# Five engine lists laid out anew in a five-layer graph network, and one result moved to another buffer

### What is the reference?

```python
def gat0(x, adj, W, a):                 # layer 0's two attentions: adj None, then adj
    h = x @ W; e = leaky_relu(f1(h)[:, :, None] + f2(h)[:, None, :], 0.2)
    e = where(adj > 0, e, -inf) if adj is not None else e
    return elu(softmax(e, axis=2) @ h)

out = relu(x @ mlp1_w + mlp1_b)                    # 32 graphs, 512 nodes, 256 features
out = elu(gat0(out, None, W_fc, a_fc)) + out       # 512 wide, no mask
out = relu(out @ mlp2_w + mlp2_b)
out = relu(elu(gat0(out, adj, W_hand, a_hand)) + out)
x = layernorm(x + out)
x = layernorm(x + attention_8_heads(x, adj, prior=adj) @ W_out.T)
x = layernorm(x + elu(attention_4_heads(x, adj)))
x = layernorm(x + elu(attention_4_heads(x, adj)))
```

### What does the change do?

All lists of steps get a new order. In TensorE's list xT.0 moves to the end of the iteration, among h.1, and mlp1.0 and mlp1.1 come ahead of heads.3, mlp1.2 and mlp1.3 behind it; xT.2 moves behind h.0.2. In VectorE's list rest1.3.1 comes ahead of T.3.0, and much of attention 1's work (divide1, residual1) behind norm.3. In ScalarE's list exps.3 comes ahead of h.1.0. o3T is a view of hpA, the buffer of attention 0's quotients, instead of xTA, with waits to match. The lists of the DMA queue and of GpSimd, rotated likewise, are left out below.

```diff
...
     "tensor": """
-        ~~heads.3.0.0 ~~heads.3.1.0 ~score.1 ~~heads_n.3.0.0 ~~heads.3.2.0 ~~heads_n.3.0.1 ~~heads_n.3.1.0
-        ~~heads_n.3.1.1 ~~heads.3.0.1 ~~heads.3.1.1 ~~heads_n.3.2.0 ~~heads.3.3.0 ~~heads_n.3.2.1
-        ~~heads.3.2.1 ~~heads.3.3.1 ~~heads_n.3.3.0 ~~heads_n.3.3.1 ~~skip.0 xT.0 ~res.0 ~wide_out.1.0 ~res.1
-        ~wide_out.1.1 ~wide_out.1.2 ~wide_out.1.3 mlp1.0 mlp1.1 mlp1.2 mlp1.3 ~~xT.4 ~~h.4.0 ~~h.4.1 ~~h.4.2
-        ~~h.4.3 ~xT.2 ~skip.2 ~~rows.4 ~h.2.0 ~h.2.1 ~h.2.2 ~~score.4 ~h.2.3 h.0.0 ~rows.2 h.0.1 h.0.2
-        ~score.2 h.0.3 ~~heads_n.4.0.0 rows.0 ~~heads.4.0.0 ~~heads_n.4.0.1 ~~heads.4.1.0 ~~heads.4.0.1
-        ~~heads_n.4.1.0 ~~heads.4.1.1 ~~heads.4.2.0 ~~heads.4.2.1 ~~heads_n.4.1.1 ~~heads_n.4.2.0
-        ~~heads.4.3.0 ~~heads_n.4.2.1 ~~heads.4.3.1 score.0 ~all_v.0 ~all_v.1 ~~heads_n.4.3.0 ~~~skip.4
-        ~~heads_n.4.3.1 ~heads.2.0.0 ~heads.2.0.1 ~heads.2.1.0 ~all_v.2 ~all_v.3 ~heads.2.2.0 ~heads.2.1.1
-        ~heads.2.2.1 ~heads.2.3.0 den wide_out.0.0 ~heads.2.3.1 ~heads.2.4.0 ~heads.2.5.0 ~heads.2.4.1
-        wide_out.0.1 ~skip.1 ~heads.2.6.0 ~heads.2.5.1 ~heads.2.6.1 ~heads.2.7.0 ~heads.2.7.1 wide_out.0.2
-        wide_out.0.3 ~oT skip.3 ~wout.0 ~wout.1 mlp2.0 mlp2.1 ~xT.3 ~h.3.0 ~h.3.1 ~h.3.2 ~h.3.3 ~rows.3 h.1.0
-        h.1.1 ~score.3 h.1.2 h.1.3 rows.1""",
+        ~mlp1.0 ~mlp1.1 ~~rows.1 ~~~heads.3.0.0 ~~~heads_n.3.0.0 ~~~heads.3.1.0 ~~~heads_n.3.0.1
+        ~~~heads_n.3.1.0 ~~~heads.3.0.1 ~~~heads.3.1.1 ~~~heads.3.2.0 ~~score.1 ~~~heads_n.3.1.1
+        ~~~heads.3.2.1 ~~~heads_n.3.2.0 ~~~heads.3.3.0 ~skip.0 ~~~heads_n.3.2.1 ~~~heads_n.3.3.0
+        ~~~heads.3.3.1 ~~~heads_n.3.3.1 ~mlp1.2 ~mlp1.3 ~skip.1 ~~wide_out.1.0 ~~wide_out.1.1 ~~wide_out.1.2
+        ~~res.0 ~~wide_out.1.3 ~~res.1 ~~~xT.4 ~~~h.4.0 ~~~h.4.1 ~~~h.4.2 ~~~h.4.3 ~~~rows.4 ~h.0.0 ~~~score.4
+        ~h.0.1 ~h.0.2 ~~xT.2 ~h.0.3 ~~h.2.0 ~~h.2.1 ~~h.2.2 ~~h.2.3 ~rows.0 ~skip.4 ~~rows.2 ~~~heads_n.4.0.0
+        ~~~heads_n.4.0.1 ~~~heads.4.0.0 ~~score.2 ~~~heads_n.4.1.0 ~~~heads_n.4.2.0 ~~~heads.4.0.1
+        ~~~heads.4.1.0 ~score.0 ~~~heads.4.1.1 ~~~heads.4.2.0 ~~~heads_n.4.1.1 ~~~heads.4.3.0 ~~~heads.4.2.1
+        ~~~heads_n.4.2.1 ~~~heads.4.3.1 ~~~skip.3 ~~~heads_n.4.3.0 ~~~heads_n.4.3.1 ~~all_v.0 ~~all_v.1
+        ~~all_v.2 ~~heads.2.0.0 ~~heads.2.0.1 ~~all_v.3 ~~heads.2.1.0 ~den ~~heads.2.2.0 ~~heads.2.1.1
+        ~wide_out.0.0 ~~heads.2.2.1 ~wide_out.0.1 ~~heads.2.3.0 ~~~skip.2 ~~heads.2.3.1 ~wide_out.0.2
+        ~~heads.2.4.0 ~~heads.2.5.0 ~~heads.2.4.1 ~~heads.2.6.0 ~~heads.2.5.1 ~~heads.2.6.1 ~~heads.2.7.0
+        ~~heads.2.7.1 ~wide_out.0.3 ~~oT ~~wout.0 ~~wout.1 ~mlp2.0 ~mlp2.1 ~~xT.3 ~~h.3.0 ~~h.3.1 ~~h.3.2
+        ~~h.3.3 ~~rows.3 ~h.1.0 ~h.1.1 ~~score.3 ~h.1.2 xT.0 ~h.1.3""",
     "vector": """
-        ~~rows.3.1 ~~score.3.1 ~~score.3.2 ~~products.3.0 ~~products.3.1 ~~rest1.3.0 ~~T.3.0 ~~rest1.3.1
-        ~~T.3.1 ~rows.1.0 ~~N.3.0 ~rows.1.1 ~~T.3.2 ~score.1.0 ~~N.3.1 ~~T.3.3 ~score.1.1 ~~N.3.2
-        ~~combine.3.0.0 ~~N.3.3 ~wide_weights.1.0 ~~combine.3.0.1 ~wide_weights.1.1 ~~combine.3.1.0
-        ~wide_weights.1.2 ~mask.0 ~mask.1 ~~combine.3.1.1 ~~combine.3.2.0 ~wide_weights.1.3 ~~combine.3.2.1
-        ~~combine.3.3.0 ~mask.2 ~~combine.3.3.1 ~mask.3 ~~quotient.3.0 ~~quotient.3.1 ~divide1.0
-        ~~residual3.3.0.0 ~divide1.1 ~~residual3.3.0.1 ~~residual3.3.1.0 ~~stats.3.0 ~divide1.2
-        ~~residual3.3.1.1 ~divide1.3 ~~stats.3.1 ~residual1.0.0 ~~stats.3.2 ~residual1.0.1 ~~stats.3.3
-        ~residual1.1.0 ~residual1.0.2 ~residual1.1.1 ~~norm.3 ~residual1.1.2 ~stats.1.0 ~stats.1.1 ~stats.1.2
...
-        ~~residual3.4.0.1 fold.2.0 ~~stats.4.0 ~~residual3.4.1.1 ~residual2.0 fold.2.1 ~stats.2.0 fold.3.0
-        ~residual2.1 fold.3.1 ~stats.2.1 ~stats.2.2 ~stats.2.3 ~norm.2 ~~stats.4.1 ~~stats.4.2 ~~stats.4.3
-        ~~norm.4 ~score.3.0 ~rows.3.0""",
+        ~~~quotient.4.0 ~den ~~~residual3.4.0.0 ~~combine.2.0.0 ~divide.0 ~~~quotient.4.1 ~~combine.2.0.1
...
+        ~~stats.2.0 ~fold.3.1 ~~residual2.1 ~~stats.2.1 ~~stats.2.2 ~~stats.2.3 ~~norm.2 ~~~stats.4.0
+        ~~~stats.4.1 ~~~stats.4.2 ~~~stats.4.3 ~~~norm.4 ~~score.3.0 ~~rows.3.0 ~~rows.3.1 ~~score.3.1
+        ~~score.3.2 ~~products.3.0 ~~products.3.1 ~~rest1.3.0 ~~rest1.3.1 ~~T.3.0 ~~N.3.0 ~~T.3.1 ~rows.1.0
+        ~~N.3.1 ~~T.3.2 ~rows.1.1 ~~combine.3.0.0 ~~N.3.2 ~~T.3.3 ~~combine.3.0.1 ~score.1.0 ~~combine.3.1.0
+        ~score.1.1 ~~N.3.3 ~wide_weights.1.0 ~wide_weights.1.1 ~~combine.3.1.1 ~~combine.3.2.0 ~mask.0
+        ~~combine.3.2.1 ~~combine.3.3.0 ~wide_weights.1.2 ~wide_weights.1.3 ~~combine.3.3.1 ~mask.1
+        ~~quotient.3.0 ~~quotient.3.1 ~mask.2 ~mask.3 ~~residual3.3.0.0 ~~residual3.3.1.0 ~~residual3.3.0.1
+        ~~residual3.3.1.1 ~~stats.3.0 ~~stats.3.1 ~~stats.3.2 ~~stats.3.3 ~divide1.0 ~divide1.1 ~~norm.3
+        ~divide1.2 ~divide1.3 ~residual1.0.0 ~residual1.0.1 ~residual1.1.0 ~residual1.0.2 ~residual1.1.1
+        ~residual1.1.2 ~stats.1.0 ~stats.1.1 ~stats.1.2 ~~rows.4.0 ~stats.1.3 ~~rows.4.1 ~~score.4.0
+        ~~score.4.1 ~~score.4.2 ~~products.4.0 ~~rest1.4.0 ~norm.1 ~~T.4.0 ~~products.4.1 ~~T.4.1 ~~N.4.0
+        ~~T.4.2 ~~rest1.4.1 ~~N.4.1 ~~T.4.3 rows.0.0 ~score.2.0 ~rows.2.0 ~rows.2.1 ~~N.4.2 ~score.2.1
+        ~~combine.4.0.0 rows.0.1 ~score.2.2 ~products.2.0 ~products.2.1 ~rest1.2.0 ~rest1.2.1 ~~N.4.3
...
+        wide_weights.0.0 wide_weights.0.1 ~~combine.4.3.0 ~~combine.4.3.1 ~T.2.0 wide_weights.0.2 ~T.2.1
+        wide_weights.0.3 ~T.2.2 ~T.2.3""",
     "scalar": """
-        ~h.1.0 ~h.1.1 ~~exps.3 ~h.1.2 ~h.1.3 ~~step.3.0 ~~step.3.1 ~rows.1 ~~step.3.2 ~~step.3.3 ~exps.1
-        ~~elu.3.0 ~~elu.3.1 xT.0 ~elu.1.0 ~elu.1.1 mlp1.0 mlp1.1 ~~xT.4 ~~h.4.0 mlp1.2 ~~h.4.1 ~~h.4.2 mlp1.3
...
-        elu.0.0 elu.0.1 elu.0.2 ~oT elu.0.3 mlp2.0 ~xT.3 ~h.3.0 ~h.3.1 mlp2.1 ~h.3.2 ~h.3.3 ~rows.3""",
+        ~~~elu.4.0 ~~all_v.2 ~~all_v.3 ~~step.2.5 ~elu.0.0 ~~step.2.6 ~~~elu.4.1 ~elu.0.1 ~~step.2.7 ~elu.0.2
+        ~~oT ~elu.0.3 ~mlp2.0 ~~xT.3 ~~h.3.0 ~mlp2.1 ~~h.3.1 ~~h.3.2 ~~h.3.3 ~~rows.3 ~~exps.3 ~h.1.0 xT.0
+        ~h.1.1 ~~step.3.0 ~h.1.2 ~h.1.3 ~~step.3.1 ~rows.1 ~~step.3.2 ~~step.3.3 mlp1.0 mlp1.1 ~exps.1
+        ~~elu.3.0 ~~elu.3.1 mlp1.2 mlp1.3 ~elu.1.0 ~~xT.4 ~elu.1.1 ~~h.4.0 ~~h.4.1 ~~h.4.2 ~~h.4.3 ~~rows.4
...
@@ -251,7 +253,7 @@
         for name, st in (("A", A), ("B", Bs), ("C", C)):
             st.xT = sb("xT" + name, [P, KD, NODES])
             st.hp = sb("hp" + name, [P, NT, D])
-        A.o3T = A.xT
+        A.o3T = A.hp[:, :, :].rearrange("p t d -> p (t d)").rearrange("p (k n) -> p k n", k=KD)
         A.zb = A.rb = A.rden = sb("zbA", [P, NODES])
         Bs.zb = Bs.rb = Bs.hp[:, 0:2, :].rearrange("p t d -> p (t d)")
         A.pT_sum = A.hp[:, 0:2, :].rearrange("p t d -> p (t d)")
@@ -599,6 +601,7 @@
                     if k == 0:
                         if follows(r):
                             gp.wait_ge(L[0].sum2.sem, L[0].sum2.upto(r, 0))
+                            gp.wait_ge(product_done["res",].sem, product_done["res",].upto(r, 0))
                     gp.wait_ge(L[0].pT_steps.sem, L[0].pT_steps.upto(r, k + 2))
                     if k:
                         gp.wait_ge(pT_summed.sem, pT_summed.upto(r, k))
@@ -744,6 +747,8 @@
                     dve.wait_ge(*is_ready(job, r))
                     if c == 0:
                         dve.wait_ge(rden_ready.sem, rden_ready.upto(r, 1))
+                        if follows(r):
+                            dve.wait_ge(product_done["res",].sem, product_done["res",].upto(r, 0))
                     if c >= 2 or follows(r):
                         dve.wait_ge(L[0].sum2.sem, L[0].sum2.upto(r, c - 1))
                     dve.tensor_tensor(half(A.hp, c % 2), bank(job)[:, :], A.rden[:, :], ALU.mult).then_inc(
@@ -961,11 +966,8 @@
                     act.activation(out, bank(job)[:, :], ACT.Relu, bias=bias).then_inc(signal.sem, 1)
 
                 def xT(r, l):
-                    if l == 0:
-                        if follows(r):
-                            act.wait_ge(product_done["res",].sem, product_done["res",].upto(r, 0))
                     if follows(r):
-                        before = product_done[{0: ("h", 1), 2: ("wout",), 3: ("h", 4), 4: ("h", 3)}[l]]
+                        before = product_done[{0: ("mlp1",), 2: ("wout",), 3: ("h", 4), 4: ("h", 3)}[l]]
                         act.wait_ge(before.sem, before.upto(r, 0))
                     for k in range(KD):
                         copy(("xT", l, k), r, L[l].stage.xT[:, k, :], L[l].xT_ready)
@@ -981,6 +983,9 @@
                     relu(("mlp1", c), r, A.oT[:, c, :], mlp1_ready, b1[:, c:c + 1])
 
                 def mlp2(r, c):
+                    if c == 0 and follows(r):
+                        act.wait_ge(product_done["h", 1].sem, product_done["h", 1].upto(r, 0))
+                        act.wait_ge(product_done["res",].sem, product_done["res",].upto(r, 0))
```

(57 more changed lines are left out.)

### What did one profiled run look like?

One profiled execution on the slowest core, in us unless ns is written; L12 is line 12 of the kernel. 1 busy time (PEld: TensorE's weight loads), 2 busy tenths in 40 slices (PEclk: granted clock), 3 DMA queues, 4 the chain that ended last, 5 costly groups with the idle time before them and its releaser, 6 DMA issues.

```text
span 4456.2 us, 125970 instructions
## 1 busy us (share of the span) xinstructions
PE 3998.6 (90%) x48676; PEld 3106.2 (70%) x48676; DVE 3724.0 (84%) x7308; ACT 2596.0 (58%) x4935; POOL 984.3 (22%) x716
## 2 busy tenths in 40 slices
PE   6899999899999999999999999999999999999964
PEld 4677766677777677667777667777677777667763
DVE  5688889888888888888888888898888888898886
ACT  2556555656555666555665555665556565656553
POOL 0122212212212222112222122222122222122221
PEclk8999999999999999999999999999999999999987
DMA  2111111111111111111111111111111111111110
GB/s 73 44 38 54 53 45 47 58 34 58 50 43 52 51 40 59 45 42 58 49 42 58 40 46 59 42 49 56 42 47 59 40 51 51 46 47 58 37 47 30
DMA packets 108207, 215.98 MB, mean 48 GB/s; under 512 B 17824, under 2 KB 19616, under 8 KB 107744
## 3 DMA queue, kind: packets, MB, share of 16 engines
q1 hardware_dynamic: 93120, 158.25, 11.5%
q0 software_dynamic: 13824, 50.34, 3.4%
q10 hardware_dynamic: 800, 0.00, 0.0%
HBM read 190.58 MB, written 17.96 MB: 47 GB/s over the span
## 4 chain that ended last, share of the span: by engine, by line
PE 56%; DVE 19%; issue 10%; DMA 7%; ACT 7%; DVEq 1%; SPq 0%; POOL 0%; ACTq 0%; POOLq 0%
PE bank L1121 30%; PE bank L1202 18%; DMA f_rows<-f_dram 5%; DVE tm L843 4%; ACT tm L1055 3%; PE bank L1247 3%; PE bank L1113 3%; DVE regionB L829 3%; DVE nm L849 2%; PE bank L1230 2%; DMA f_dram<-rows 2%; DVE regionC L836 2%; DVE zbA L740 1%; ACT rows L1007 1%; DVE regionA L731 1%
## 5 line engine op out<-in xcount | busy, mean ns | idle before, releaser
L1055 ACT ACTIVATE tm<-f_rows,steep 128x512 bf16<-128x512 f32 x2048 | 1288.6, 710 | 125.9 <-DMA f_rows<-f_dram 73.5
L1202 PE MATMUL bank<-regionC,tm 128*128 128x65 bf16 x12288 | 496.6, 203 | 216.3 <-DVE regionC L836 183.0
L1202 PEld LDWEIGHTS bank<-regionC,tm 128*128 128x128 bf16 x12288 | 462.4, 104 | 233.4 <-DVE regionC L836 165.0
L589 POOL TENSOR_TENSOR rstd<-ve,minus_half 128x4 f32<-128x4 f32 x128 | 142.6, 1114 | 2010.4 <-DVE ve L808 2010.4
L595 POOL TENSOR_TENSOR regionC<-regionC 128x520 bf16<-128x520 f32 x256 | 369.4, 1462 | 921.8 <-DVE regionC L836 921.8
L1202 PE MATMUL bank<-regionC,nm 128*128 128x65 bf16 x12288 | 465.9, 197 | 58.5 <-DVE nm L849 58.3
L1202 PEld LDWEIGHTS bank<-regionC,nm 128*128 128x128 bf16 x12288 | 429.2, 99 | 73.4 <-issue 48.2
L1121 PE MATMUL bank<-wx,regionA 128*128 128x256 f32 (+1 forms) x2048 | 462.5, 381 | 1.7 <-DVE wx L631 1.7
L1121 PE MATMUL bank<-regionA 128*128 128x512 f32 x1024 | 460.5, 598 | 0.0
L843 DVE TENSOR_TENSOR tm<-tm,maskT 128x2048 bf16<-128x2048 bf16 x256 | 366.0, 1430 | 93.2 <-ACT tm L1055 93.1
L1202 PEld LDWEIGHTS bank<-regionB,tm 128*128 128x128 bf16 x12288 | 400.8, 97 | 52.5 <-issue 43.4
(11 more groups left out here) (155 smaller groups left out, 7016.0 us busy)
## 6 DMA issues: line engine op xcount, KB each, us to landing
f_rows<-f_dram SPq DMA_DIRECT2D x576, 256.0 KB, 3.3
x_in<-in_x_dram POOLq DMA_DIRECT2D x32, 512.0 KB, 4.4
xB<-in_x_dram POOLq DMA_DIRECT2D x32, 512.0 KB, 4.4
out_dram<-tC POOLq DMA_DIRECT2D x32, 512.0 KB, 3.4
w<-in_L_gnn_mlp_w_dram SPq DMA_DIRECT2D x2, 512.0 KB, 7.0
regionC<-in_adj_dram SPq DMA_DIRECT2D x1, 1024.0 KB, 8.7
wx<-in_L_gnn_W_fc_dram SPq DMA_DIRECT2D x1, 1024.0 KB, 11.2
f_dram<-rows SPq DMA_DIRECT2D x64, 2.0 KB
```

Of the source, the lines that this page charges most:

```text
L589: gp.tensor_tensor(ly.rstd[:, :], ly.ve[:, :], minus_half[:, :], ALU.pow).then_inc(ly.rstd_ready.sem, 1)
L1055: act.activation(tm[tm_slot[job]][:, t, :], f1_rows[f1_slot["f1", l, h]][:, :], ACT.Relu, scale=STEEP, bias=L[l].steep[:, t, h:h + 1]).the ...
L1202: last = pe.matmul(out[:, t * n:(t + 1) * n], w[:, j, t * P:(t + 1) * P], x, start=(t == 0 and j == 0 and part == 0), stop=(t == NT - 1 an ...
```

### How long did it take before?

| | before |
|---|---|
| median of three runs | 4451.01 us (4446.0 to 4455.49) |
| the profiled execution's own time | 4457.74 us |
| its span | 4456.2 us |
| PE busy | 3998.6 us, 90% |
| DVE busy | 3724.0 us, 84% |
| ACT busy | 2596.0 us, 58% |
| POOL busy | 984.3 us, 22% |
| mean granted TensorE clock | 0.957 |

### What did the forecast say?

TensorE was taken as busy nearly throughout, with VectorE limiting how much of its 5.5 to 7 us gain counts: 4.3 us times 32 graphs is 138 us, 4451 - 138 = 4313, predicted as 4315 us, between 4260 and 4405.

### What happened to the run time?

The edit saved 2.4% of the run time.

The changed kernel takes 4343.58 us (median of 4 runs, 4340.51 to 4348.97), against 4453.25 us for the kernel before beside it. The ratio is 0.9758, with a 95% interval of 0.9741 to 0.9775: faster by 2.4%, 109.7 us, or 3.4 us for each of the 32 graphs.

A forecast was written before the change was run, and what follows sets the result against it.

The forecast's parts named there:

- The wait of 5.6 us ahead of layer 3's heads: TensorE's largest wait, 5.60 us idle until VectorE's second remainder; transposes of the next x and half the first product fill it.
- With the clock kept up, another 1 to 2 us could go: After that wait TensorE's clock is 0.50 for 3.7 us; full clock would save another 1 to 2 us.
- TensorE's gain is 5.5 to 7 us: Per graph: 3.5 us of product, about 1 us of transposes, 1.2 us earlier heads, 1 to 2 us of clock.
- The 133.5 us a graph: The cost of one graph in the steady part before the change, with TensorE busy for nearly all of it.
- VectorE must follow, and had no slack: VectorE's layer 3 normalisation ends at 2128.2, TensorE's transposes of it start at 2128.69, so VectorE must finish earlier too.
- The deferred work lands in waits of VectorE that follow: Two divisions and five residual passes of layer 1, some 4 us, move behind layer 3's normalisation into later VectorE waits.
- The heads start 1.2 us earlier: VectorE's second remainder goes ahead of layer 3's first T, so the heads start some 1.2 us earlier, the remainder's length.
- About 5 us can be followed, 4.3 us a graph are taken: VectorE can follow about 5 us of TensorE's gain; 4.3 us a graph assumed, as VectorE is nearly full later.
- Filling and draining stay as they are: The time outside the steady part, at the start and end of the span, stays about the same.
- The full stretch of layers 4, 2 and 0: The later stretch where VectorE is full for 43.01 of 44 us and nothing is removed.
- The feared slowdown: Deferred layer 1 work delays layer 2's start into VectorE's full stretch, giving 4483 us; chance of slower 0.11.

### Why was the prediction right in direction and near in size, and which terms missed?

**The cause.** The time fell from 4453 to 4344 us because two changes met in one stretch of the iteration, from layer 3's heads to the transposes of layer 4. TensorE had 30.5 us of work in it before and has 25.0 after. The stretch shrank from 30.5 to 27.1 us; the other two changed by less than half a microsecond. Half of the first product and a set of transposes moved into TensorE's idle time ahead of the heads, and VectorE's list puts off seven short operations of attention 1 (two divisions and five residual passes), so that its normalisation comes earlier. With the first alone, in the old lists, the kernel took 4494.4 us, 44 us more than before. With the new lists and the product put back behind the heads it took 4416.6 us, 34 us less. Together they give 110 us. With the product put back, the normalisation was done 2.2 us before TensorE came to use it; with both, the two engines arrive within 0.1 us of each other. Four of attention 1's passes cut to one column, in place of any reordering, gained 61 us where the product had been moved and 4 us where it had not. So VectorE's work ahead of the normalisation is on the path only once TensorE is relieved. The clock is part of the gain: in the steady part its mean was 0.97 before, 0.98 with the product moved alone, and 1.00 after.

**Point by point.**

- *The wait of 5.6 us ahead of layer 3's heads can be filled.* Right. 1.8 us of it are left in the iteration shown.
- *With the clock kept up, another 1 to 2 us could go.* Half right. The granted clock behind the wait, 0.50 before, is 1.00, and the heads of layers 3 and 4 are busy for 61 us less over the span, 1.9 us a graph. But TensorE's busy time as a whole fell by 22.5 us, 0.7 us a graph, as other matmuls took 39 us more.
- *TensorE's gain is 5.5 to 7 us.* The sum is wrong as added up: 3.5 us of product, 1 us of transposes and 1.2 us of an earlier start make 5.7, and with the 1 to 2 us of the clock 6.7 to 7.7. It bore on nothing, since VectorE's smaller figure set the forecast. The 133.5 us a graph at its start were a little low, too; the mean before was 134.2.
- *VectorE must follow, and had no slack.* Right, and the decisive point. Its normalisation ended 0.5 us before TensorE used it, and with the product moved and VectorE's list as it was, TensorE waited 2.87 us for it. The prediction did not say what moving the product alone would cost; it was 44 us.
- *The deferred work lands in waits of VectorE that follow.* Right. In the 17 us around and behind the start of layer 4's transposes (from 1 us ahead of it) VectorE waited 6.6 us a graph before and 2.3 after (medians).
- *The heads start 1.2 us earlier, because the second remainder comes before the first mask.* This step failed. The heads start 17.1 us behind layer 3's transposes in both kernels, and with that pair swapped back the kernel takes 4338.8 us, no more than the 4343.6 us of the change. The first mask waits for ScalarE's steps, which start 0.7 us later than before, and takes 1.73 instead of 1.50 us. TensorE is not free earlier either: 1.5 us of the wait that seemed open went to the return of its loop, which had lain hidden inside the 5.6 us. The term was 1.2 us and measured zero.
- *About 5 us can be followed, 4.3 us a graph are taken.* From the first to the last set of layer 3's transposes, 31 graphs, it took 4159.5 us before (197.3 to 4356.8) and 4039.2 us after (205.4 to 4244.6): 120 us, or 3.9 us a graph. Besides the missing 1.2 us, TensorE now waits 1.7 us for VectorE's masks while it works on the heads (0.81, 0.69 and 0.21 us).
- *Filling and draining stay as they are.* Not quite. The first transposes of layer 3 come at 205.4 us instead of 197.3, and from the last ones to the end of the span it takes 102.8 instead of 99.4 us. So 11 of the 120 us won in the steady part went back there; which part of the new lists costs them was not tried.
- *The full stretch of layers 4, 2 and 0.* The deferred work did not lengthen it: from layer 4's transposes to layer 3's it took 86.75 us before and 86.35 after. The feared slowdown did not come.

The forecast of 4315 us was 29 us too low: 18 us from the steady part (138 us forecast, 120 measured; 4 of them because 4.3 us were counted 32 times, and there are 31 intervals between 32 graphs) and 11 us from filling and draining.

**What stays open.** Why ScalarE's first steps of layer 3 start 0.7 us later after their transposes is not known; moving the store of y out of their way left the time at 4342.9 us. That the deferral, and no other part of the new lists, accounts for what the product's move could not do alone is in part argued. Thinning four of the passes brought 61 us of the 151 us that lie between the kernel with the product moved alone (4494.4) and the changed one (4343.6). VectorE's way from its first mask to the end of the normalisation was 33.3 us (median) in the one and 28.9 in the changed kernel with the mask ahead of the second remainder again, as in the old list; those 4.4 us are about the summed length of the seven operations put off. The deferral alone was not run, nor was the rest of the new order of any list.

### What carries over to other kernels?

In this kernel idle time of the busiest engine could be filled for a gain only when the next thing it waited for also came earlier; otherwise the wait moved, and it cost more at its new place. Before filling a wait, look at the end of the stretch that is shortened: here the other engine's result arrived half a microsecond before its use, so both lists had to be cut. A wait may also hide costs, here 1.3 us at the start of a list, that come out when it is filled.

### What did the runs show of the hardware?

**The start of TensorE's list costs about 1.3 us where nothing hides it.** There the loop returns. Before the change PE's list began with layer 3's heads, behind the 5.6 us wait, and "issue" waits came to 8.7 us in all. After it the list begins with mlp1.0, and PE stands on "issue" for 36.7 us in 28 times just there. In the old lists with the product moved, where the list again begins with the heads, the wait followed to them:

```profile
PE bank L1206 <- issue: 41.3, 28, 2.2
```

So the wait goes with the place where the loop returns, and not with one product. What the engine does in it was not shown. The page Runtime: NRT & Kernel Launch of the Trainium skill (Instruction fetch mechanics) says that a taken branch to a place outside the fetched window makes the engine fetch its instructions first; no run here shows such a fetch at that place. The smaller of the two queues of instructions does not go with the wait: it carries 159 packets after against 23 before, but 29 in the old lists with the product moved, where the wait is 41.3 us.

**GpSimd and VectorE slow each other.** Before, GpSimd's four remainders of layer 3 ran as 2.06 us for two and, beside VectorE's T and N, 3.96 us for two. VectorE's T and N that ran beside those two kept 1.21 and 1.26 us, and the next T took 1.95. After, with both of VectorE's remainders ready at once, they run in one row beside T.3.0 and N.3.0:

```profile
2173.52 6.97 POOL L597 TENSOR_TENSOR regionC<-regionC 128x520 bf16<-128x520 f32 x4 [7.55 <-DVE regionC L841]
```

VectorE's T.3.0, N.3.0 and the following T take 1.73, 1.96 and 2.07 us there, against 1.2 us for the same operation later in the list. SBUF — State Buffer of the Trainium skill (Who interferes with whom) says that a VectorE instruction with two inputs in SBUF contends with a GpSimd instruction that reads SBUF; the durations agree. The lengthening shows now on one engine and now on the other. Here it cost nothing in the end: putting the first mask ahead of VectorE's second remainder again, which freed 39 us of VectorE's time, left the kernel at 4338.8 us.
